# A token's two expert outputs are kept by expert number, and the lower ones are gathered once seven experts' tiles are stored

## The chip, the cores and the metric

The kernel runs on one core of one Trainium2 chip. The metric is the device time of one execution in microseconds (us). TensorE is PE, VectorE is DVE, ScalarE is ACT, GpSimd is POOL and SyncE is SP below.

## The reference

The program is a stack of four layers on 2048 tokens of 256 features, each an attention block and a feed-forward block, both added to x through a gate. Two of the four feed-forward blocks (layers 1 and 2, counted from 0) are mixtures of eight experts of which each token takes two:

```
# layer 1 (hidden 1024); layer 2 the same with hidden 512, its own normalisation, and a residual x inside
w, ind = top_k(x_flat @ Wr, 2);  w = softmax(w)
out = sum over e of combine[:, e] * (gelu(x_flat @ W1[e] + b1[e]) @ W2[e] + b2[e])
x = x + tanh(g_ffn[l]) * out
```

So a token's result in such a block is the weighted sum of two expert outputs, and it doesn't matter which of the two is added first.

Counted by the reference's own routing with its inputs, rounded up to tiles of 128 rows, the eight experts need 6, 6, 4, 5, 2, 6, 4, 3 tiles in layer 1 and 6, 4, 7, 4, 3, 4, 4, 4 in layer 2. Seven experts are 33 and 32 tiles, all eight are 36 in both layers.

## The kernel before

The tokens of an expert layer are routed (`route`, L2042 to L2050) and a plan is made (`plan`, from L2053): DVE works out for each of the 4096 pairs of token and choice a row in a list sorted by expert, in which each expert begins on a tile of 128 rows. `pos[:, m, t]` holds the row for choice m (0 is the better of the two by score, 1 the second) of the 16 token tiles t; `gt[:, 6]` and `gt[:, 7]` hold the weights of choice 0 and 1. `upto_e` holds how many tiles there are up to and with each expert.

`sparse` then runs NT = 39 tiles, the most that can be needed; those past the last real one are computed too and nobody reads them. The tiles are unrolled as turns on PE, ACT and DVE. In a turn PE transposes the tile's tokens (L1059), multiplies into the hidden layer (L1069), transposes that (L1081) and multiplies out (L1089). DVE's part is the low halves of the operands (L2171, L2173, L2187), the bias into PSUM (L2181) and the copy of the output to `yo` (L2196). SP stores `yo` into `ys_sorted` in DRAM (L501, two buffers, semaphores `ys_out[0]` and `ys_out[1]` for even and odd tiles) and loads later tiles (L497). POOL loads and splits the weights of experts 2 to 7 (L686, L689; a small operation at L697 stands behind each wait for an expert's tiles) and gathers the tokens of the tiles from DRAM with indirect DMAs (L702): 8, 10, 16 and 5 of them.

When POOL has split the last expert it waits for the stores of all 39 tiles, and then issues 32 gathers (L736), one for each token tile t and choice m, in the order t = 0 m = 0, t = 0 m = 1, t = 1 m = 0 and so on. The gather k goes into `yg[:, k, :]` (32 rows of `wslot`), and its landing is told by semaphore `yg_in[k % 8]`; from k = 8 on each waits until DVE has added gather k - 8.

DVE, after its last turn, does `keys_low` (L1826) of token group 0 of the next layer, and then for every pair of token tiles four additions to x (L2223), and after each four token tiles (a group) the statistics (L1659), variances (L1670, L1673), `keys_low` of the next group (or `queries`, L1841, after the last) and `group_scales` (L1687 to L1692). ACT normalises the group from that (L1318); PE transposes it (L757) and multiplies it into the queries (L798). Meanwhile PE makes keys and values of the next layer from the context (L772, L779), which need no x. ACT splits keys (L1299) and queries (L1337); SP stores both to `qk_parts` in DRAM and POOL loads them as `stack`. The next layer's attention begins with the first L869 on PE.

SP's `load_ternary`, in the queue between the key and query stores of layer 3, waits for 24 of the 32 additions of layer 2.

Of the kernel before, what the change touches and what calls it, by code (L numbers as in the profile page):

```python
# [28 lines left out]
I32 = mybir.dt.int32  # L29
U32 = mybir.dt.uint32  # L30
ALU = mybir.AluOpType
# [66 lines left out]
def build(nc, io, upto=8):  # L98

    ctx = ExitStack()  # L100
    with ctx:
# [36 lines left out]
        upto_e = sb("upto_e", [1, 8], I32)  # L138
        gone = sb("gone", [P, 2])
# [235 lines left out]
        def added(k):  # L375

            return k // 4 * 4 + (1, 3, 2, 4)[k % 4]

# [10 lines left out]
        def _(sp):  # L389
# [25 lines left out]
            def load_ternary():  # L415

                sp.wait_ge(y_done[2], 24)
# [114 lines left out]
        def _(pool):  # L532
# [55 lines left out]
            for l in lo_l:  # L588
# [86 lines left out]
                if l in (1, 2) and ffn(l):  # L675
# [55 lines left out]
                    for p in range(2):  # L731
                        pool.wait_ge(ys_out[p], 16 * ((NT + 1 - p) // 2) * l)
                    for k in range(FED[l]):
                        if k >= 8:
                            pool.wait_ge(y_done[l], added(k - 8))
                        nc.gpsimd.indirect_dma_start(yg[:, k, :], None, ys,  # L736
                                                     bass.IndirectOffsetOnAxis(pos[:, k % 2, k // 2:k // 2 + 1], 0)
                                                     ).then_inc(yg_in[k % 8], 16)
# [3 lines left out]
        def _(pe):  # L742
# [291 lines left out]
            def sparse(l):  # L1034
# [63 lines left out]
                pe.wait_ge(route_v[l], ROUTE + 3)  # L1098
# [554 lines left out]
        def _(dve):  # L1653
# [398 lines left out]

            def plan(l):  # L2053
# [8 lines left out]
                tt, ts = nc.vector.tensor_tensor, nc.vector.tensor_scalar  # L2062
                for m in range(2):
                    nc.vector.tensor_tensor(eq[:, m], iotas[:, 0:8].unsqueeze(1).broadcast_to([P, TILES, 8]),
                                            gt[:, m, :].unsqueeze(2).broadcast_to([P, TILES, 8]), ALU.is_equal
                                            ).then_inc(route_v[l], 1)
# [3 lines left out]
                assert k == ROUTE + 3  # L2070
# [69 lines left out]
                for e in range(8):  # L2140
                    if e == 0:
                        then(ts(tile_e[:, 0, :], iotas[:, 0:NT], escan[:, es, 0:1], None, ALU.is_ge))
                    else:
# [10 lines left out]
                ts(upto_e[:], upto[0:1], 1.0 + (NT + 1) * (l - 1), None, ALU.add).then_inc(tables, 1)  # L2154
# [3 lines left out]
                                               ALU.mult, ALU.add).then_inc(idx_done, 1)  # L2158

            def sparse(l):  # L2160
# [53 lines left out]
                keys_low(l + 1, 0)  # L2214
                if l == 2:
                    dve.wait_ge(ln_x, 1)
                for t in range(0, TILES, 2):
                    for n in range(4):
                        at, k = t + n % 2, 2 * (t + n % 2) + n // 2
                        dve.wait_ge(yg_in[k % 8], 16 * (FED[l] // 8 * (l - 1) + k // 8 + 1))  # L2220
                        if n >= 2:
# [243 lines left out]
```

## Time and profile before

| | us |
|---|---|
| median of 3 runs | 1683.18 (1678.93 to 1683.19) |
| profiled execution's own time | 1668.3 |
| its span | 1666.5 |

| engine | busy us | share of the span | instructions |
|---|---|---|---|
| PE matmul | 1334.2 | 80% | 9463 |
| DVE | 986.3 | 59% | 2697 |
| ACT | 861.1 | 52% | 1708 |
| POOL | 660.4 | 40% | 707 |

The profile names a line of the kernel as L and its number. A timeline row gives the start and the length of a piece of work in us, the engine, the line, the operation, what it writes and reads, how many instructions are merged, and in square brackets how long the engine was idle before it and what ended that. "remote" in such brackets is a signal of which the profile finds no sender just before; "issue" is idle time in which nothing that the profile shows was waited for. The granted TensorE clock is given as a share of full speed.

### The profile page before, as it was taken

The page shows a single profiled execution, that of the slowest core. Times are in us where ns is not written, and L with a number is a line of the kernel's source. Part 1 is how long each engine was busy: PE and PEld are TensorE (multiplying, and loading weights), DVE is VectorE, ACT ScalarE, POOL GpSimd, SP SyncE. Part 2 cuts the span into 40 slices and gives each one's busy share as a digit, 9 for nine tenths or more (in the row PEclk, how much of TensorE's full clock was granted, in tenths as well). Part 3 has the DMA queues.
Part 4 walks back from the last instruction along what each step waited for, and adds up shares of the span by engine and source line. Part 5 has one row for each costly group of instructions (what it writes and reads, how often), then busy time and mean ns, then how long its engine had stood idle before and what let it go on. Part 6 is the DMA issues. An engine that isn't in the chain of part 4 may idle for free.

```text
span 1666.5 us, 29096 instructions
## 1 busy us (share of the span) xinstructions
PE 1334.2 (80%) x9463; PEld 958.9 (58%) x9490; DVE 986.3 (59%) x2697; ACT 861.1 (52%) x1708; POOL 660.4 (40%) x707
## 2 busy tenths in 40 slices
PE   1489769987998497999995699846799867995986
PEld 1255459954555386999973356525688534554433
DVE  7479763336876632333335488672355446876797
ACT  2257644434885243555533388533456333885564
POOL 5574340014730377448025473017643444633000
PEclk9999979997999698999997799967799986998998
DMA  9997110079942134353134996113553469840001
GB/s 303 260 172 105 30 65 1 1 221 198 134 62 83 42 126 133 122 207 110 39 101 149 249 125 88 34 55 113 162 189 106 150 194 173 128 67 1 0 14 38
DMA packets 143790, 189.63 MB, mean 114 GB/s; under 512 B 21808, under 2 KB 110256, under 8 KB 143600
## 3 DMA queue, kind: packets, MB, share of 16 engines
q0 software_dynamic: 79264, 103.35, 32.3%
q1 hardware_dynamic: 64384, 84.41, 15.1%
q8 instruction: 85, 1.39, 0.4%
q14 instruction: 57, 0.47, 0.1%
HBM read 128.96 MB, written 50.99 MB: 108 GB/s over the span
## 4 chain that ended last, share of the span: by engine, by line
PE 56%; DVE 14%; DMA 8%; issue 7%; ACT 7%; POOL 4%; another core or an unknown queue 4%; ACTq 1%; SPq 0%; DVEq 0%; POOLq 0%
PE PS L1089 9%; PE PS L1069 9%; PE PS L923 7%; PE PS L869 6%; PE PS L896 3%; PE PS L1081 3%; DMA stack<-mt 3%; DVE nm L1897 2%; PE PS L906 2%; DMA qk_parts<-q_parts 1%; PE PS L960 1%; PE PS L972 1%; DMA wslot<-ys_sorted,pos 1%; DVE xng L1783 1%
## 5 line engine op out<-in xcount | busy, mean ns | idle before, releaser
L1897 DVE TENSOR_REDUCE nm<-PS 128x2 f32<-128x512 f32 x384 | 251.5, 679 | 52.5 <-PE PS L869 52.5
L1089 PE MATMUL PS<-weights,hh 128*128 x936 | 190.4, 293 | 21.8 <-issue 18.2
L869 PE MATMUL PS<-stack 48*128 48x256 f32 x1024 | 142.4, 360 | 53.5 <-DVE nm L1893 20.5
L1069 PE MATMUL PS<-weights,xh 128*128 x468 | 172.8, 424 | 15.4 <-issue 6.8
L1089 PEld LDWEIGHTS PS<-weights,hh 128*128 128x128 f32 x936 | 153.0, 193 | 23.1 <-issue 22.7
L1391 ACT ACTIVATE probs<-PS 128x512 f32<-128x512 f32 x256 | 139.0, 595 | 51.2 <-PE PS L896 23.2
L869 PEld LDWEIGHTS PS<-stack 48*128 48x128 f32 x1024 | 85.7, 207 | 137.7 <-issue 58.9
L586 POOL DMA_DIRECT2D stack<-mt x128 | 71.3, 557 | 220.4 <-ACT mt L1400 218.0
L1391 ACT ACTIVATE xng<-PS 128x512 f32<-128x512 f32 x256 | 139.0, 595 | 34.3 <-PE PS L896 15.3
L1512 ACT ACTIVATE hh<-PS 128x512 fp32r<-128x512 f32 x117 | 65.8, 596 | 155.5 <-PE PS L1081 130.9
L1089 PE MATMUL PS<-weights,hl 128*128 x468 | 133.4, 285 | 1.1 <-issue 1.1
L896 PE MATMUL PS<-stack 49*128 49x256 f32 x1024 | 113.1, 299 | 9.5 <-DMA stack<-mt 6.7
L736 POOL DMA_INDIRECT wslot<-ys_sorted,pos x64 | 61.9, 967 | 147.1 <-DMA ys_sorted<-yo 113.2
L1893 DVE CUSTOM_DVE_ANT_0 PS<-PS,wslot 128x256 f32<-128x256 f32 x256 | 101.4, 450 | 28.5 <-DMA iotas<-iotas_dram 16.6
L1069 PEld LDWEIGHTS PS<-weights,xh 128*128 128x128 f32 x468 | 92.2, 197 | 41.6 <-issue 23.0
L896 PEld LDWEIGHTS PS<-stack 49*128 49x128 f32 x1024 | 85.2, 199 | 18.9 <-issue 10.2
L1069 PE MATMUL PS<-weights,xl 128*128 x234 | 95.3, 407 | 0.3 <-issue 0.2
L1502 ACT ACTIVATE PS<-bb 128x512 f32 x117 | 67.2, 596 | 53.6 <-issue 53.0
L565 POOL DMA_DIRECT2D stack<-qk_parts x128 | 68.6, 536 | 60.1 <-DMA qk_parts<-q_parts 46.7
L1089 PEld LDWEIGHTS PS<-weights,hl 128*128 128x128 f32 x468 | 90.9, 194 | 1.3 <-issue 1.3
L686 POOL TENSOR_TENSOR weights<-weights,zero 128x4096 fp32r<-128x4096 f32 (+1 forms) x12 | 63.7, 5304 | 64.6 <-DMA weights<-W_dram 64.5
L2187 DVE TENSOR_TENSOR hl<-PS,hh 128x512 fp32r<-128x512 f32 x117 | 76.6, 682 | 18.1 <-issue 10.8
(309 smaller groups left out, 3092.1 us busy)
## 6 DMA issues: line engine op xcount, KB each, us to landing
stack<-qk_parts POOLq DMA_DIRECT2D x128, 256.0 KB, 4.0
qk_parts<-stack SPq DMA_DIRECT2D x32, 512.0 KB
qk_parts<-q_parts SPq DMA_DIRECT2D x32, 512.0 KB, 7.9
stack<-qk_parts POOLq DMA_DIRECT2D x128, 128.0 KB, 3.6
weights<-W_dram POOLq DMA_DIRECT2D x12, 1024.0 KB, 8.1
ys_sorted<-yo SPq DMA_DIRECT2D x78, 128.0 KB
wide<-ctxT_dram SPq DMA_DIRECT2D x16, 512.0 KB, 7.0
weights<-W_dram POOLq DMA_DIRECT2D x12, 512.0 KB, 5.5
```

What stands on the lines that cost most here:

```text
L565: nc.gpsimd.dma_start(rows(first, 1), part[0:DH]).then_inc(stack_in[b % SLOTS], 16)
L586: nc.gpsimd.dma_start(stack[MAXROW:MAXROW + 65:64, b % SLOTS, 0, c:c + 2, :].rearrange("p c n -> p (c n)"), mt[:, j % 4, :]).then_inc(row_ ...
L869: mm = pe.matmul(PS[:, (2 * t + h) % 3, qt * S:(qt + 1) * S], q[rows, qt * P:(qt + 1) * P], kk[rows], start=True, stop=True)
L896: mm = pe.matmul(PS[:, 3 + (2 * t + h) % 3, kt * S:(kt + 1) * S], kk[rows, kt * P:(kt + 1) * P], q[rows], start=(l > 0 or kt == 0), stop=( ...
L923: mm = pe.matmul(PS[32 * strip:32 * strip + 32, 6, 0:S], vpad[:, 2 * b + kt, (DH + 1) * head:(DH + 1) * head + 32], probs_at(t, h)[:, kt * ...
L1069: add = lambda x, w: pe.matmul(PS[:, hid_bank(p) + h, :], x[:, p, c, :], w, start=False, stop=True, skip_group_check=True)
L1089: add = lambda x, w: pe.matmul(o, x, w, start=False, stop=True, skip_group_check=True)
L1391: nc.scalar.activation(probs_at(t, h), PS[:, 3 + (2 * t + h) % 3, :], ACT.Exp, scale=SCALE).then_inc(exp_done, 1)
L1502: nc.scalar.activation(PS[:, hid_bank(p) + h, :], bb[:, ds(off + (D + h * 512), 512)], ACT.Identity).then_inc(pre_done, 1)
L1893: ins = nc.vector.tensor_tensor_reduce(ps, ps, mask_b[:, b, 0, row], -1.0, -MASKED * 4, ALU.add, ALU.min, nm[:, j % 2, at + qt:at + qt + 1])
L1897: nc.vector.tensor_reduce(nm[:, j % 2, at:at + 2], PS[:, (2 * t + h) % 3, :].rearrange("p (q n) -> p q n", q=2), AX.X, ALU.max, negate=Tru ...
L2187: nc.vector.tensor_tensor(hl[:, at].rearrange("p j t -> p (j t)"), PS[:, 3 + h, :], hh[:, at].rearrange("p j t -> p (j t)").bitcast(F32), ...
```

## The change

DVE sorts a token's two choices by expert number instead of by score: `pos[:, 0]` is the row of the lower expert number and `pos[:, 1]` that of the higher, by two operations more in `plan`. A new function `by_expert`, after DVE's turn 4, orders the weights the same way (8 small operations) and writes four further numbers into `upto_e` (5 small operations): the counts of stores of even and odd tiles up to expert 6 and up to expert 7. POOL waits by these numbers, read into a register, instead of for all 39 stores: it issues the 16 lower gathers when the tiles of experts 0 to 6 are stored, and the 16 upper gathers when those of expert 7 are. It no longer waits for DVE's additions. The landing of four gathers is told by one semaphore. DVE adds the 16 lower ones first (eight, then `keys_low` of group 0, then eight), and then by group of four token tiles the upper ones, the statistics and the rest. `load_ternary` waits for 28 additions, which are again all but those of the last group.

```diff
@@ -135,8 +135,8 @@
         table = sb("table", [1, 3, NT], I32)
-        upto_e = sb("upto_e", [1, 8], I32)
-        gone = sb("gone", [P, 2])
+        upto_e = sb("upto_e", [1, 12], I32)
+        gone = sb("gone", [P, 5])
         iotas = sb("iotas", [P, P])
@@ -372,10 +372,6 @@
-        def added(k):
-            return k // 4 * 4 + (1, 3, 2, 4)[k % 4]
         def xn_slot(u, g):
@@ -414,7 +410,7 @@
-                sp.wait_ge(y_done[2], 24)
+                sp.wait_ge(y_done[2], TILES + 12)
                 sp.dma_start(wslot[:, 0, 0:2048].rearrange("p (c h) -> p c h", c=KC),
@@ -728,14 +724,16 @@
                     pool.wait_ge(placed, l)
-                    for p in range(2):
-                        pool.wait_ge(ys_out[p], 16 * ((NT + 1 - p) // 2) * l)
-                    for k in range(FED[l]):
-                        if k >= 8:
-                            pool.wait_ge(y_done[l], added(k - 8))
-                        nc.gpsimd.indirect_dma_start(yg[:, k, :], None, ys,
-                                                     bass.IndirectOffsetOnAxis(pos[:, k % 2, k // 2:k // 2 + 1], 0)
-                                                     ).then_inc(yg_in[k % 8], 16)
+                    pool.wait_ge(placed, 2 * l)
+                    for m in range(2):
+                        for p in range(2):
+                            at = 8 + 2 * p + m
+                            pool.wait_ge(ys_out[p], pool.value_load(upto_e[0:1, at:at + 1], min_val=16, max_val=16 * (NT + 1)))
+                            nc.gpsimd.tensor_tensor(gone[:, 1 + 2 * m + p:2 + 2 * m + p], zero[:], zero[:], ALU.add)
+                        for t in range(TILES):
+                            nc.gpsimd.indirect_dma_start(yg[:, 2 * t + m, :], None, ys,
+                                                         bass.IndirectOffsetOnAxis(pos[:, m, t:t + 1], 0)
+                                                         ).then_inc(yg_in[GROUPS * m + t // 4], 16)
@@ -1095,7 +1093,7 @@
-                pe.wait_ge(route_v[l], ROUTE + 3)
+                pe.wait_ge(route_v[l], ROUTE + 5)
                 every = picked[:].rearrange("p t e -> p (t e)")
@@ -2050,6 +2048,8 @@
+            planned = {}
             def plan(l):
@@ -2060,14 +2060,18 @@
                 tt, ts = nc.vector.tensor_tensor, nc.vector.tensor_scalar
+                tt(gt[:, 8, :], gt[:, 0, :], gt[:, 1, :], ALU.min).then_inc(route_v[l], 1)
+                tt(gt[:, 9, :], gt[:, 0, :], gt[:, 1, :], ALU.max).then_inc(route_v[l], 1)
+                k += 2
+                dve.wait_ge(route_v[l], k)
                 for m in range(2):
                     nc.vector.tensor_tensor(eq[:, m], iotas[:, 0:8].unsqueeze(1).broadcast_to([P, TILES, 8]),
-                                            gt[:, m, :].unsqueeze(2).broadcast_to([P, TILES, 8]), ALU.is_equal
+                                            gt[:, 8 + m, :].unsqueeze(2).broadcast_to([P, TILES, 8]), ALU.is_equal
                                             ).then_inc(route_v[l], 1)
...
                 then(tt(picked[:], eq[:, 0], eq[:, 1], ALU.add))
-                assert k == ROUTE + 3
+                assert k == ROUTE + 5
@@ -2151,11 +2155,45 @@
                 ts(table[0:1, 2, :], spot[0:1], float(BIAS), None, ALU.mult)
-                ts(upto_e[:], upto[0:1], 1.0 + (NT + 1) * (l - 1), None, ALU.add).then_inc(tables, 1)
+                ts(upto_e[:, 0:8], upto[0:1], 1.0 + (NT + 1) * (l - 1), None, ALU.add).then_inc(tables, 1)
                 dve.wait_ge(idx_mm, 2 * l)
...
                                                ALU.mult, ALU.add).then_inc(idx_done, 1)
+                planned[l] = k
+            def by_expert(l):
+                k = planned[l]
+                def then(ins):
+                    nonlocal k
+                    k += 1
+                    ins.then_inc(route_v[l], 1)
+                    dve.wait_ge(route_v[l], k)
+                tt, ts = nc.vector.tensor_tensor, nc.vector.tensor_scalar
+                upto, odd, even = escan[0:1, 1, 6:8], escan[0:1, 2, 6:8], escan[0:1, 3, 6:8]
+                then(ts(odd, upto, 0.5, -0.25, ALU.mult, ALU.add))
+                then(ts(odd, odd, MAGIC, -MAGIC, ALU.add, ALU.add))
+                then(tt(even, upto, odd, ALU.subtract))
+                ts(upto_e[:, 8:10], even, 16.0, 16.0 * ((NT + 1) // 2) * (l - 1), ALU.mult, ALU.add)
+                ts(upto_e[:, 10:12], odd, 16.0, 16.0 * (NT // 2) * (l - 1), ALU.mult, ALU.add).then_inc(placed, 1)
+                g = lambda n: gt[:, n, :]
+                tt(g(10), g(0), g(1), ALU.is_gt).then_inc(route_v[l], 1)
+                k += 1
+                then(tt(g(11), g(0), g(1), ALU.is_lt))
+                for n, (a, b) in enumerate(((6, 11), (7, 10), (6, 10), (7, 11))):
+                    ins = tt(g(12 + n), g(a), g(b), ALU.mult)
+                then(ins)
+                tt(g(6), g(12), g(13), ALU.add)
+                then(tt(g(7), g(14), g(15), ALU.add))
+            def add_slot(l, m, t):
+                dve.wait_ge(yg_in[GROUPS * m + t // 4], 64 * l)
+                nc.vector.scalar_tensor_tensor(x_res[:, t, :], yg[:, 2 * t + m, :], gt[:, 6 + m, t:t + 1], x_res[:, t, :],
+                                               ALU.mult, ALU.add).then_inc(y_done[l], 1)
@@ -2211,30 +2249,28 @@
                     turn(i)
-                keys_low(l + 1, 0)
+                    if i == 4:
+                        by_expert(l)
                 if l == 2:
                     dve.wait_ge(ln_x, 1)
-                for t in range(0, TILES, 2):
-                    for n in range(4):
-                        at, k = t + n % 2, 2 * (t + n % 2) + n // 2
-                        dve.wait_ge(yg_in[k % 8], 16 * (FED[l] // 8 * (l - 1) + k // 8 + 1))
-                        if n >= 2:
-                            dve.wait_ge(y_done[l], 2 * t + n - 1)
-                        nc.vector.scalar_tensor_tensor(x_res[:, at, :], yg[:, k, :], gt[:, 6 + n // 2, at:at + 1], x_res[:, at, :],
-                                                       ALU.mult, ALU.add).then_inc(y_done[l], 1)
-                    if t % 4:
-                        g = t // 4
-                        stats(2 * l + 2, t - 2)
-                        stats(2 * l + 2, t - 1)
-                        dve.wait_ge(y_done[l], 2 * t + 4)
+                for t in range(TILES // 2):
+                    add_slot(l, 0, t)
+                keys_low(l + 1, 0)
+                for t in range(TILES // 2, TILES):
+                    add_slot(l, 0, t)
+                for g in range(GROUPS):
+                    dve.wait_ge(y_done[l], TILES)
+                    for t in range(4 * g, 4 * g + 4):
+                        add_slot(l, 1, t)
+                    for t in range(4 * g, 4 * g + 4):
+                        dve.wait_ge(y_done[l], TILES + t + 1)
                         stats(2 * l + 2, t)
-                        stats(2 * l + 2, t + 1)
-                        group_variances(2 * l + 2, g)
-                        if g + 1 < GROUPS:
-                            keys_low(l + 1, g + 1)
-                        else:
-                            queries(l + 1, 0)
-                        group_scales(2 * l + 2, g)
+                    group_variances(2 * l + 2, g)
+                    if g + 1 < GROUPS:
+                        keys_low(l + 1, g + 1)
+                    else:
+                        queries(l + 1, 0)
+                    group_scales(2 * l + 2, g)
                 queries(l + 1, 1)
```

## Rows read from the trace of the kernel before

**Rows 1.** The page, fifth part: the gathers (count, busy us, mean ns, idle us before).
```profile
L736 POOL DMA_INDIRECT wslot<-ys_sorted,pos x64 | 61.9, 967 | 147.1 <-DMA ys_sorted<-yo 113.2
```

**Rows 2.** Timeline of PE: the first attention matmuls of layers 2 and 3.
```profile
938.99 0.50 PE L869 MATMUL PS<-stack 48*128 48x256 f32 x4 [2.50 <-DVE q_parts L1841]
...
1387.20 0.80 PE L869 MATMUL PS<-stack 48*128 48x256 f32 x4 [5.31 <-DVE q_parts L1841]
```

**Rows 3.** Timeline of DVE: output copies, tiles 32, 33, 38 (layer 1), 31, 38 (layer 2).
```profile
820.63 0.42 DVE L2196 COPY yo<-PS 128x256 f32<-128x256 f32 x1 [1.69 <-PE PS L1089]
...
827.36 0.42 DVE L2196 COPY yo<-PS 128x256 f32<-128x256 f32 x1 [1.70 <-PE PS L1089]
...
859.71 0.42 DVE L2196 COPY yo<-PS 128x256 f32<-128x256 f32 x1 [3.31 <-PE PS L1089]
...
1281.64 0.41 DVE L2196 COPY yo<-PS 128x256 f32<-128x256 f32 x1
...
1307.66 0.42 DVE L2196 COPY yo<-PS 128x256 f32<-128x256 f32 x1 [1.87 <-PE PS L1089]
```

**Rows 4.** Timeline of POOL: first, 25th and last of layer 1's 32 gathers.
```profile
862.74 1.04 POOL L736 DMA_INDIRECT wslot<-ys_sorted,pos  x1 [72.61 <-DMA ys_sorted<-yo]
...
900.96 0.94 POOL L736 DMA_INDIRECT wslot<-ys_sorted,pos  x1 [8.10 <-DVE x_res L2223]
...
909.70 1.07 POOL L736 DMA_INDIRECT wslot<-ys_sorted,pos  x1 [0.30 <-DVE x_res L2223]
```

**Rows 5.** Chain of work that ended last, 860 to 940 us (start, us, what).
```profile
881.85 14.81 another core or an unknown queue
```

**Rows 6.** Timeline of DVE: group 2 of layer 1's tail, the last scales of both tails.
```profile
900.20 3.26 DVE L2223 SCALAR_TENSOR_TENSOR x_res<-wslot,gt,x_res 128x256 f32<-128x256 f32 x8
903.38 1.40 DVE L1659 BATCH_NORM_STATS2 st<-x_res 128x6 f32<-128x256 f32 x4
...
908.44 0.20 DVE L1692 SCALAR_TENSOR_TENSOR sml<-mv,sml 128x4 f32<-128x4 f32 x1
...
919.09 0.16 DVE L1692 SCALAR_TENSOR_TENSOR sml<-mv,sml 128x4 f32<-128x4 f32 x1
...
1371.26 0.16 DVE L1692 SCALAR_TENSOR_TENSOR sml<-mv,sml 128x4 f32<-128x4 f32 x1
```

**Rows 7.** Timeline of ACT: its waits of over 5.5 us for a signal without a sender.
```profile
589.61 1.09 ACT L1512 ACTIVATE hh<-PS 128x512 fp32r<-128x512 f32 x2 [5.54 <-remote]
...
634.55 0.60 ACT L1507 ACTIVATE hn<-PS 128x512 f32<-128x512 f32 x1 [9.30 <-remote]
...
896.68 1.09 ACT L1299 ACTIVATE stack<-PS 128x512 fp32r<-128x512 f32 x2 [14.83 <-remote]
...
1173.07 0.60 ACT L1512 ACTIVATE hh<-PS 128x512 fp32r<-128x512 f32 x1 [13.67 <-remote]
...
1343.93 1.26 ACT L1299 ACTIVATE stack<-PS,cols 128x512 fp32r<-128x512 f32 x2 [14.30 <-remote]
```

**Rows 8.** Timeline of POOL: gathers of expert inputs, which begin or end a burst.
```profile
563.12 1.06 POOL L702 DMA_INDIRECT xg<-x_tokens,idx  x1 [34.70 <-issue]
...
613.84 1.03 POOL L702 DMA_INDIRECT xng<-x_tokens,idx  x1
...
632.69 0.95 POOL L702 DMA_INDIRECT late<-x_tokens,idx  x1 [0.30 <-issue]
...
1154.88 1.02 POOL L702 DMA_INDIRECT xng<-x_tokens,idx  x1 [0.16 <-issue]
```

**Rows 9.** Timeline of PE: token transposes of two successive tiles of layer 1.
```profile
619.78 0.38 PE L1059 MATMUL PS<-ident,wide 128*128 128x128 f32 x2
...
642.01 0.38 PE L1059 MATMUL PS<-ident,xg 128*128 128x128 f32 x2
```

**Rows 10.** Busy time by stretch: PE, PEld, DVE, ACT, POOL, clock, DMA share, GB/s.
```profile
620.00:638.00 18.00, 6.50 (x35) 4.64 (x34) 0.82 (x3) 3.62 (x7) 11.42 (x14) 0.70 0.32 90
```

**Rows 11.** Timeline of DVE: a small operation of the plan.
```profile
1103.77 0.17 DVE L2093 TENSOR_SCALAR escan<-escan 128x8 f32<-128x8 f32 x1
```

## The prediction

> **What bounds the kernel now.** I read the page first, its fifth part. The 64 gathers of expert outputs stand there with 147.1 us of idle time of POOL before them, most of it for the stores of output tiles [rows 1]: POOL has nothing to do for the last 72.6 us of layer 1's tiles, and then has 32 gathers in a row [rows 4]. So I looked at the two tails, from the copy of the last tile's output on DVE to the first attention matmul on PE. Layer 1: 859.71 to 938.99, 79.3 us [rows 2, 3]. Layer 2: 1307.66 to 1387.20, 79.5 us [rows 2, 3]. The feed-forward blocks of the other layers are not touched.
>
> What is in a tail? The gathers are issued every 1.25 us and run from 862.74 to 910.77, 48.0 us, of which 8.1 are a pause before the 25th, in which POOL waits for DVE's additions [rows 4]. Behind the pause stands a piece of 14.81 us from 881.85 in which the chain finds no sender [rows 5]; ACT is the engine that waits there, for 14.83 us [rows 7]. When the last gather has landed, DVE ends the last group at 919.25, and 19.7 us remain to the first matmul of the attention. In layer 2 that rest is 1371.42 to 1387.20, 15.8 us [rows 2, 6]. So three things make a tail: the gathers, a freeze near their end, and a closing part.
>
> **The freeze** deserves a look, for it isn't tied to the tails. ACT waits for a signal without a sender 13.67 us up to 1173.07 and 9.30 us up to 634.55, both among the tiles [rows 7]. In both places POOL has begun 16 gathers of expert inputs, at 613.84 and 1154.88 [rows 8]. In the first, PE's token transpose, which follows the tiles' pitch of 6.73 us (827.36 less 820.63) [rows 3], comes 22.2 us after the one before, a slip of 15.5 us [rows 9]. The freeze ends some 3 us after the last gather's 633.64 [rows 8]. The burst of 563.12 was 18 gathers long and froze only near its end, for 5.54 us [rows 7, 8]; that of 862.74 ran 19 us before its freeze [rows 4, 5].
>
> **The change part by part.** From the tile counts, in layer 1 the lower gathers may start when tile 32 is stored and the upper ones after tile 35; in layer 2 after tiles 31 and 35; tile 35 is out three pitches after tile 32 there and four (of 3.72 us, 26.02 by 7) after tile 31 here [rows 3]. The copies of tiles 32 and 31 are at 820.63 and 1281.64 [rows 3]; the last store takes from 860.13 to the 862.74 at which POOL starts, 2.6 us [rows 3, 4]. So the lower bursts start near 823.6 and 1284.6 and take 16 x 1.25 = 20 us. The upper ones could start near 843.7 and 1304.7 and end near 864 and 1325, and land a few us later. POOL had been idle there.
>
> The tail that is then left has no gather in it and goes by DVE. Eight additions take 3.26 us [rows 6], so 16 lower ones 6.5, with 1.3 for `keys_low`: 7.8 us. A group costs four additions, 1.6, and what stood from 903.38 to 908.64, 5.3 [rows 6]: 6.9, four times 27.6. By the time of the additions the upper rows have landed (group 0 wants them 8 us into the tail). PE's key passes and ACT's roots lie beside this; I allow 3 us for where they don't, an estimate between 0 and the 5.3 of one group's own work. With 0.4 for the copy and the closing 19.7 and 15.8 the tails are 58.5 and 54.6 us. That is 20.8 and 24.9 less: 45.7 us together, the freeze of each tail included.
>
> What it adds. `plan` gets two small operations and one wait on the way to the first tile, 0.17 us each and 0.04 between [rows 11]: 0.4 a layer, on the path. `by_expert` is 13 such operations, 2.7 us of DVE between turns 4 and 5. DVE is idle for half of a turn, but its low half of the hidden layer is due within about 0.4 us of PE's need, so up to 2.3 us of it show, once per layer; bounds 0 and 2.7. POOL's register reads and its four small operations (`gone`) lie in its idle time. The gathers now share DRAM and the DMA engines with the loads and stores of tiles; the bounds are 0 and the 12.5 to 15.5 of a freeze, and apart from the freeze I take 1 us a layer. Together 7 us. Behind POOL's new waits stand only the clearing of `vpad`, the next weights and the stack loads, which came after the gathers before too. DVE waits for four landings at a time in place of one, which costs nothing when all have landed; if that cover is gone, up to 3 x 1.25 us. SP's `load_ternary` waits for the same group as before, and the query stores behind it are not due earlier. Larger tables and `value_load` of four numbers: nothing.
>
> Sum without any new freeze: -45.7 + 7 = -39 us. With a freeze in the new places, its price goes off again. I take 8 us a layer, 16 in all: between the 5.54 of the burst that began with POOL at rest and the 13.67 of one that began right behind a split [rows 7, 8]. The new lower bursts begin with POOL at rest, and 20 us is just about as long as the tail's burst ran unharmed. That gives -23. Against the profiled execution's own 1668.3 us it is 1645; against the median, which is 14.9 above it, 1660.
>
> **Weighed against the Trainium skill.** The gathers among the tiles keep the 0.95 and 0.30 of the tails: 613.84 to 633.64 is 19.8 us for 16, with DVE copying to and from PSUM all the while [rows 8]. "SBUF — State Buffer" (the section "SBUF: two separate sides") warns that a DVE operation in a two-port mode holds the port pair it shares with GpSimd, so that descriptors of GpSimd's DMAs aren't written, and gives some 3100 ns in place of 620 ns for one; as an estimate from that page a burst of 16 would last 50 us, run past the last tile and leave nothing gained. The row decides for 20 us. In the freeze the DMA engines were at 0.32 of their time [rows 10]. "DMA: Bandwidth & Descriptors" (the section "SWDGE vs HWDGE vs iDMA") says that an engine goes round its queues in turn; by that rule other transfers lose only turns in a burst, and the sum would be that without a freeze. The trace disagrees as far as signals go, whatever holds them.
>
> **The rivals.**
> 1. No freeze in the tiles: -39, 1644 us. For it: the long tail burst did no harm for 19 us. Against: both bursts of 16 among tiles froze.
> 2. One full freeze a layer, 15.5 and 12.5 [rows 9, 7]: -39 + 28 = -11, 1672 us.
> 3. Slower: a full freeze in both bursts of each layer. The lower one holds PE before the last real tiles are out, so that the upper one starts later, some 859 and 1312, and runs beside the three tiles that nobody reads, which PE must still do before the tail. Its freeze lasts until 3 us after its end, so the last tile ends near 890 in place of 860 and near 1335 in place of 1308: 57 us of slips, -39 + 57 = +18, 1701 us. It decides from 39 us of slips on. For it: four of the five long bursts froze for 9 us or more [rows 7]. Against: the burst at 563.12 [rows 8], and that a slip late in the burst falls into the tail, where DVE has adding to do.
> 4. The change doesn't do what it says, because the tail is held by something else (the key passes or the query stores): within 5 us of 1683. The closing part of 10 to 20 us speaks for a part of that, but 48 us of gathers are too long for it.
>
> **How the numbers follow.** Forecast 1660, own range 1650 to 1668, 0.32. Rival 1: 0.15 (1640 to 1650). Rival 2: 0.18 (1668 to 1680). Rival 3: 0.27 (1688 to 1710). Rival 4: 0.08. A difference of 0.3%, 5 us, is about what a measurement of this kernel can tell from none. Faster by more: 0.32, 0.15 and two thirds of 0.18, 0.59. Within: the rest of rival 2 and rival 4, 0.14. Slower: 0.27. The range 1640 to 1702 leaves out some 0.05 below and 0.12 above.
>
> **What would show it.** The lower gathers near 824 and 1285 and the upper ones 20 us later; no wait of DVE's additions for landings; tails of 55 to 60 us; the last `yo` copy at its old place plus some 4 us for the first part and plus the freeze for the rest. PE's token transposes among tiles 33 to 38, at 6.73 and 3.7 us, show a freeze directly. The prediction is wrong if these slip by over 20 us a layer, or if the tails stay over 65 us.

## The result, and the profile after

The change makes the kernel slower: 1703.86 us (median of 10 runs, 1695.89 to 1709.18) against 1677.08 us for the kernel before on the same chip (10 runs, 1667.83 to 1683.19), a ratio of 1.0164 with a 95% interval of 1.0132 to 1.0196. The profiled execution took 1706.86 us, its span is 1705.1 us, 38.6 us more than the span before. The prediction said 1660 us and faster; what came is its rival 3 (1701 us), with its mechanism. That the number comes so near is in part luck: rival 3 forecast 18 us more than the kernel before, and 26.8 came, on medians of which the earlier one is 6 us below the 1683 that it started from.

The first reading is the one that the prediction asked for: the copies of the output tiles on DVE (start, length in us; in brackets the idle time before and what ended it). They are tiles 32, 33, 34, 35, 36, 37 and 38 of layer 1, and then tiles 31, 33, 34 and 38 of layer 2.

```profile
835.55 0.42 DVE L2234 COPY yo<-PS 128x256 f32<-128x256 f32 x1 [1.69 <-PE PS L1087]
842.36 0.42 DVE L2234 COPY yo<-PS 128x256 f32<-128x256 f32 x1 [1.77 <-PE PS L1087]
863.25 0.41 DVE L2234 COPY yo<-PS 128x256 f32<-128x256 f32 x1
870.91 0.42 DVE L2234 COPY yo<-PS 128x256 f32<-128x256 f32 x1 [1.71 <-PE PS L1087]
880.78 0.42 DVE L2234 COPY yo<-PS 128x256 f32<-128x256 f32 x1 [4.77 <-remote]
896.66 0.42 DVE L2234 COPY yo<-PS 128x256 f32<-128x256 f32 x1 [6.08 <-PE PS L1087]
905.09 0.42 DVE L2234 COPY yo<-PS 128x256 f32<-128x256 f32 x1 [4.77 <-PE PS L1087]
...
1311.40 0.41 DVE L2234 COPY yo<-PS 128x256 f32<-128x256 f32 x1
...
1326.18 0.42 DVE L2234 COPY yo<-PS 128x256 f32<-128x256 f32 x1 [6.61 <-remote]
1338.71 0.41 DVE L2234 COPY yo<-PS 128x256 f32<-128x256 f32 x1
...
1369.98 0.42 DVE L2234 COPY yo<-PS 128x256 f32<-128x256 f32 x1 [10.72 <-remote]
```

Before, tile 38 of layer 1 was copied 39.1 us after tile 32, and tile 38 of layer 2 26.0 us after tile 31 [rows 3]. Now it is 69.5 and 58.6 us: the tiles slip by 30.5 and 32.6 us, 63.0 together. Tile 34 alone comes 20.9 us after tile 33 in place of 6.7. POOL's timeline has the gathers beside it (the end of the wait for the lower rows' stores, the first and last lower gather, the two waits for the upper rows' stores, the first and last upper gather):

```profile
838.29 0.20 POOL L732 TENSOR_TENSOR gone<-zero 128x1 f32<-128x1 f32 x1 [31.75 <-DMA ys_sorted<-yo]
...
839.53 1.03 POOL L734 DMA_INDIRECT wslot<-ys_sorted,pos  x1 [0.47 <-issue]
...
858.45 0.95 POOL L734 DMA_INDIRECT wslot<-ys_sorted,pos  x1 [0.31 <-issue]
865.43 0.19 POOL L732 TENSOR_TENSOR gone<-zero 128x1 f32<-128x1 f32 x1 [6.03 <-DMA ys_sorted<-yo]
873.10 0.20 POOL L732 TENSOR_TENSOR gone<-zero 128x1 f32<-128x1 f32 x1 [7.48 <-DMA ys_sorted<-yo]
873.58 0.96 POOL L734 DMA_INDIRECT wslot<-ys_sorted,pos  x1 [0.29 <-issue]
...
892.37 0.94 POOL L734 DMA_INDIRECT wslot<-ys_sorted,pos  x1 [0.30 <-issue]
```

The lower burst runs from 839.53 to 859.40. The hold (the prediction's freeze) begins some 5 us after the burst does, with ACT's first wait for a signal without a sender from 844.46 on, and its last such wait ends at 862.43, 3 us after the burst. PE's work for tile 34 lies inside it. Tile 35, whose store the upper gathers wait for, comes late with tile 34. So POOL gets to the upper gathers at 873.58; at the undisturbed pitch that would have been near 860, right behind the lower ones. They now run beside tiles 36 to 38, which nobody reads and which PE must still finish. Both the chain of work that ended last (start, us, what) and ACT's timeline show the hold as waits for signals with no sender just before:

```profile
851.00 9.97 another core or an unknown queue
```
```profile
861.00 0.60 ACT L1505 ACTIVATE hn<-PS 128x512 f32<-128x512 f32 x1 [10.00 <-remote]
```

PE had begun the last multiplication that this wait of ACT is for at 845.48 and taken 0.39 us for it; ACT goes on at 861.00. But signals from one engine to another are not all that is late. The four transposes of each half of a tile stand on PE in one row with no wait between them, and eight take 1.03 us at 842.09; in the hold they come singly, with gaps before them (ahead of the first the kernel has waits, between the four it has none):

```profile
853.23 0.37 PE L1079 MATMUL PS<-ident,hn 128*128 128x128 f32 x1 [1.15 <-issue]
855.33 0.37 PE L1079 MATMUL PS<-ident,hn 128*128 128x128 f32 x1 [1.73 <-issue]
856.05 0.37 PE L1079 MATMUL PS<-ident,hn 128*128 128x128 f32 x1 [0.35 <-issue]
858.17 0.37 PE L1079 MATMUL PS<-ident,hn 128*128 128x128 f32 x1 [1.75 <-issue]
```

The same gaps stand on PE in the hold at 623 to 637 us of the kernel before. "The hold of signals" is therefore short for what is seen: from one step to the next, PE and ACT are late, with a signal of another engine between the steps or without one. No run tells late signals from engines that step late by themselves.

The stretch of 833 to 866 us in the view by stretch (busy us and count of PE, PE's weight loads, DVE, ACT, POOL; granted clock, DMA share, GB/s) has no engine and no DMA at its limit. The granted clock is 1.00 from 836 to 839 and 0.53 from 852 to 863, where PE is busy for 2.8 of 11 us, and the next tile's 12 multiplications into the hidden layer take 4.30 us in place of 2.76, so that a hold costs a little more than its waits:

```profile
833.00:866.00 33.00, 21.82 (x127) 18.18 (x127) 7.68 (x18) 9.83 (x20) 15.87 (x19) 0.80 0.30 88
```

The tails, on the other hand, did what the sum said. PE's first attention matmuls:

```profile
962.72 0.51 PE L867 MATMUL PS<-stack 48*128 48x256 f32 x4 [2.50 <-DVE q_parts L1839]
...
1426.86 0.80 PE L867 MATMUL PS<-stack 48*128 48x256 f32 x4 [3.51 <-DMA stack<-qk_parts]
```

905.09 to 962.72 is 57.6 us and 1369.98 to 1426.86 is 56.9 us, where there were 79.3 and 79.5 [rows 2, 3]: 44.3 us less together. With 63.0 us of slips the changed part is 18.7 us longer. The other 19.9 us of the 38.6 lie elsewhere: 9.0 before tile 0 of layer 1 (copied at 598.51, before at 589.55), 6.0 between its tiles 0 and 32, 4.8 between tiles 0 and 31 of layer 2, 1.2 between the layers, and 1.1 less behind the last tail. The first need not be the change's: in an experiment below that touches nothing ahead of tile 0 (before_spaced) that copy is at 598.79, and over all kernels here it lies between 589.6 and 599.8, in no order with what was changed. Of the second an experiment finds 5.0 us.

### The profile page after: what moved, and what is told of

Its sections match the earlier page's. It is cut to its first block, busy times and chain, and to the rows that moved or that the text cites. A ratio compares the mean times of both kernels' runs of the same rounds, so it can differ in the third digit from the quotient of the medians.

```text
span 1705.1 us, 29128 instructions
## 1 busy us (share of the span) xinstructions
PE 1339.4 (79%) x9463; PEld 967.8 (57%) x9490; DVE 993.3 (58%) x2727; ACT 863.5 (51%) x1708; POOL 662.1 (39%) x715
## 4 chain that ended last, share of the span: by engine, by line
PE 53%; DVE 13%; issue 9%; DMA 9%; ACT 7%; another core or an unknown queue 5%; POOL 3%; ACTq 1%; SPq 0%; DVEq 0%; POOLq 0%
PE PS L1087 8%; PE PS L1067 7%; PE PS L921 7%; PE PS L867 5%; DMA stack<-mt 3%; PE PS L894 3%; PE PS L1079 2%; DMA qk_parts<-q_parts 2%; PE PS L770 2%; DVE nm L1895 2%; PE PS L904 2%; PE PS L777 1%; PE PS L958 1%; DVE act L2382 1%
## 5 line engine op out<-in xcount | busy, mean ns | idle before, releaser
L1087 PE MATMUL PS<-weights,hh 128*128 x936 | 199.0, 302 | 66.3 <-DVE hl L2225 45.2
L1087 PEld LDWEIGHTS PS<-weights,hh 128*128 128x128 f32 x936 | 159.8, 202 | 71.6 <-issue 71.0
L1087 PE MATMUL PS<-weights,hl 128*128 x468 | 137.2, 293 | 1.7 <-issue 1.7
L2234 DVE COPY yo<-PS 128x256 f32<-128x256 f32 x78 | 32.9, 421 | 118.2 <-PE PS L1087 66.1
L1087 PEld LDWEIGHTS PS<-weights,hl 128*128 128x128 f32 x468 | 94.8, 203 | 0.5 <-issue 0.5
```

The source lines that it names most:

```text
L1087: add = lambda x, w: pe.matmul(o, x, w, start=False, stop=True, skip_group_check=True)
```

## The experiments

All ratios are to the kernel before on the same chip. The table has every kernel that was run. The slips are read from the copies of tiles 33 to 38 of layer 1 (32.4 us apart before) and 31 to 38 of layer 2 (26.0 us), the tails as above; all in us from one profiled execution each.

| kernel | ratio (95% interval) | slips, layers 1 and 2 | tails, layers 1 and 2 |
|---|---|---|---|
| before | 1 | 0, 0 | 79.3, 79.5 |
| the change | 1.0164 (1.0132 to 1.0196) | 30.4, 32.6 | 57.6, 56.9 |
| late | 1.0185 (1.0122 to 1.0248) | 0, 0 | 87.6, 86.7 |
| lower_early | 1.0062 (1.0037 to 1.0087) | 15.0, 17.8 | 59.8, 56.7 |
| few | 0.9944 (0.9918 to 0.9969) | 2.8, 3.5 | 57.9, 65.8 |
| direct | 0.9819 (0.9767 to 0.9871) | 0, 0 | 57.4, 54.2 |
| eight | 1.0064 (1.0035 to 1.0092) | 15.6, 19.1 | 61.1, 57.7 |
| spaced | 0.9923 (0.9896 to 0.9951) | 0, 0 | 58.9, 71.6 |
| brief | 0.9941 (0.9913 to 0.9970) | 12.3, 10.1 | 58.2, 55.1 |
| before_spaced | 1.0231 (1.0192 to 1.0269) | 0, 0 | 93.9, 90.7 |
| inputs_few | 0.9877 (0.9840 to 0.9914) | 0, 0 | 78.2, 75.6 |
| few_both | 0.9831 (0.9791 to 0.9872) | 2.8, 3.4 | 57.6, 64.8 |
| plan_late | 0.9848 (0.9794 to 0.9901) | 3.4, 4.2 | 57.6, 64.2 |
| both_spaced | 0.9792 (0.9752 to 0.9832) | 0, 0 | 59.8, 73.7 |
| plan_30 | 0.9786 (0.9748 to 0.9824) | 3.7, 5.0 | 57.4, 64.4 |
| spaced_30 | 0.9714 (0.9677 to 0.9751) | 0, 0 | 59.7, 65.3 |

### When the gathers start: late and lower_early

In `late` both series wait for all 39 stores, as before; in `lower_early` only the upper one does.

```diff
-                            at = 8 + 2 * p + m
-                            pool.wait_ge(ys_out[p], pool.value_load(upto_e[0:1, at:at + 1], ...))
-                            nc.gpsimd.tensor_tensor(gone[...], zero[:], zero[:], ALU.add)
+                            pool.wait_ge(ys_out[p], 16 * ((NT + 1 - p) // 2) * l)
```

> As the changed kernel, but both series of 16 gathers wait for the stores of all 39 tiles, as the kernel before does; the choices stay ordered by expert and the five plus eight small operations stay. Theory A (the early gathers freeze the tiles that run beside them): the tiles 33 to 38 are back at 39.1 and 26.0 us per layer, the tails are near the old 79 us, ratio to before 0.995 to 1.010. Theory B (the order by expert and by_expert's work cost the time): ratio stays at 1.012 or more, and tiles 4 and 5 of each layer show it.

> As the changed kernel, but only the lower gathers are early; the upper ones wait for the stores of all 39 tiles. Theory A: one freeze a layer among the tiles goes (of about 15 us each), tiles 33 to 38 slip by 12 to 17 us in place of 30, the tails grow from 58 us to 60 to 70: ratio 1.000 to 1.010. Theory B: no different from the changed kernel, 1.016. If the tiles still slip by 30 us, the upper burst wasn't part of it.

Without early gathers the slips are gone, and with one early series half of them remain. In layer 1 of `lower_early` tile 34 comes 20.3 us after tile 33 (838.68 and 859.02), tile 35 another 8.1 us later, and then the pitch is the old one. So it is the bursts, each for itself, that hold the tiles.

The ratio of `late`, 1.0185, is not that of theory A, which stopped at 1.010: the slips came out as A said, the time as B did. Three things stand in its profile. The copy of tile 0 comes 7.5 us later than in the kernel before; the stretches up to tiles 32 and 31 are 5.5 and 3.2 us longer, with 4.7 us at tiles 4 and 5 of layer 1, where B looked for them; and its tails are 8.3 and 7.2 us longer. It issues its 32 gathers in one row of 40.9 us, by expert number, so that group 0 is complete with the 20th and not with the 8th. Beside the row there is a hold as in the tails before, on ACT and on PE's key passes (the first and last gather, then the waits):

```profile
875.71 1.03 POOL L732 DMA_INDIRECT wslot<-ys_sorted,pos  x1 [70.94 <-DMA ys_sorted<-yo]
...
915.70 0.95 POOL L732 DMA_INDIRECT wslot<-ys_sorted,pos  x1 [0.30 <-issue]
```
```profile
917.80 1.09 ACT L1303 ACTIVATE vpad<-PS 128x512 f32<-128x512 f32 x2 [10.93 <-remote]
```
```profile
907.98 5.64 PE L768 MATMUL PS<-wide,wproj 128*128 128x512 f32 x8 [8.18 <-issue]
```

Without the early start the change costs time. How much of the 8 us is the order and how much the longer row was not told apart.

### What holds the signals: direct, few, eight, spaced and brief

`direct` has POOL copy 128 successive rows with an ordinary DMA where the change gathers: the same bytes, from the same queue, at the same places. The rows added to x are then not the tokens' own.

```diff
-                            nc.gpsimd.indirect_dma_start(yg[:, 2 * t + m, :], None, ys, ...
+                            nc.gpsimd.dma_start(yg[:, 2 * t + m, :], ys[P * (2 * t + m):P * (2 * t + m + 1), :]
```

> As the changed kernel, but each gather is replaced by POOL's plain DMA of 128 successive rows, as many bytes in rows of the same 1 KB, so what is added to x is not the tokens' own rows. Theory A3 (it is the indirect form that freezes): no slips, tails of 58 us, ratio 0.975 to 0.985. Theory A4 (any such series of 1 KB rows from POOL's queue does): slips of 10 us or more a layer, ratio 1.00 to 1.02.

No slip at all, although POOL issues faster: 16 of them in 8.49 us.

```profile
830.42 8.49 POOL L734 DMA_DIRECT2D wslot<-ys_sorted  x16 [0.26 <-issue]
```

So neither the bytes nor the queue do it; it is the gathers. `direct` changed two things at once, the form of the DMA and the rows, which are successive in DRAM and not scattered; which of the two matters was not tested. `few` lets POOL wait after every fourth gather until the four have landed:

```diff
                                                          ).then_inc(yg_in[GROUPS * m + t // 4], 16)
+                            if t % 4 == 3:
+                                pool.wait_ge(yg_in[GROUPS * m + t // 4], 64 * l)
```

> As the changed kernel, but after each four gathers POOL waits until those four have landed, so that never more than four are under way. Theory A1 (a freeze wants a backlog of gathers, since the bursts of five of the kernel before never froze): no slip of the tiles 33 to 38 over 3 us a layer, a series of 16 takes 30 to 40 us in place of 20, ratio 0.985 to 0.995. Theory A2 (the time that gathers are being issued is what counts, whatever the backlog): slips as in the changed kernel, ratio 1.01 to 1.03.

The change is then 0.6% faster than the kernel before. The 16 gathers of a series take 30 us in place of 20 (833.34 to 862.97 in layer 1), and the tiles lose 3 us a layer. The stretch of layer 1's lower series, to be set beside the one of the change above: PE is busy for 0.91 of it where it was 0.66, with more DMA traffic, not less.

```profile
833.00:871.00 38.00, 34.72 (x236) 32.11 (x234) 12.82 (x29) 14.58 (x29) 18.89 (x22) 0.96 0.39 119
```

Is it that gathers are under way without a wait for their landing, or that they come too fast? `eight` waits only after every eighth; `spaced` never waits, and has five small operations of POOL after each gather.

```diff
+                            for n in range(5):
+                                at = 5 + 5 * (TILES * m + t) + n
+                                nc.gpsimd.tensor_tensor(gone[:, at:at + 1], zero[:], zero[:], ALU.add)
```

> The change with its gathers in eights, each eight waiting until the last has landed. If what holds the signals up is a backlog that only builds up over more than eight gathers (10 us), no tile from 33 to 38 slips by over 3 us and the ratio is that of fours, 0.994, or a little better. If the hold begins with the third or fourth gather and lasts until the row of gathers ends, each eight costs some 6 to 8 us, two eights a series: slips of 12 to 16 us a series while tiles run, ratio 1.01 to 1.015.

> The change with five small operations on POOL behind each gather and no wait for landings: a gather every 2.4 to 2.8 us in place of every 1.25. If the rate at which gathers are issued is what holds the signals up, tiles 33 to 38 do not slip, a series takes some 40 us and the ratio is that of fours, 0.994. If it is that gathers are under way with no wait for their landing, or that POOL is busy at all, the slips are those of the change or longer, 25 to 40 us a layer, ratio 1.015 to 1.03.

Spaced gathers do no harm, though nothing waits for any landing. The rows of POOL (a gather, the five small operations, the next gather) give 1.9 us from gather to gather, less than the 2.4 to 2.8 expected:

```profile
834.87 0.96 POOL L734 DMA_INDIRECT wslot<-ys_sorted,pos  x1 [0.15 <-issue]
835.85 0.77 POOL L739 TENSOR_TENSOR gone<-zero 128x1 f32<-128x1 f32 x5
836.76 0.96 POOL L734 DMA_INDIRECT wslot<-ys_sorted,pos  x1
```

`eight` lies between: 4 to 5 us lost for each eight, less than the 6 to 8 expected and clearly more than in fours, and its ratio of 1.006 lies between the two that were expected. That fits a backlog which begins with the first few gathers and is worked off in each pause; it was not seen itself. `brief` has two small operations in place of five:

> The change with two small operations on POOL behind each gather in place of five: a gather every 1.4 to 1.5 us. If the signals are held up because the gathers come faster than something drains them, and that something needs nearly the 1.9 us of five operations, tiles 33 to 38 still slip by 10 us or more a layer: ratio 1.00 to 1.01. If any other operation of POOL between two gathers lets the signals through, or the limit lies just above 1.25 us, no slips: ratio 0.985 to 0.99, since the series are 15 us shorter than with five.

```profile
836.30 0.96 POOL L734 DMA_INDIRECT wslot<-ys_sorted,pos  x1 [0.15 <-issue]
...
837.77 0.96 POOL L734 DMA_INDIRECT wslot<-ys_sorted,pos  x1 [0.15 <-issue]
```

A gather every 1.47 us still costs 12.3 and 10.1 us. So the slips are 30.4 and 32.6 us with a gather every 1.25 us, 12.3 and 10.1 at 1.47 and none at 1.90: it is the rate, and an operation between two gathers is no cure by itself. The 16 gathers of `few` come to 1.9 us each as well, their waits counted in. The ratio, 0.994, is lower than expected for such slips, since the series end earlier than with five and layer 2's tail is 55.1 us in place of 71.6.

`before_spaced` puts the five operations behind the 32 gathers of the kernel before:

> The kernel before with five small operations of POOL behind each of its 32 gathers of the tail, and nothing of the change. Theory 'the rate of the gathers makes the hold, the place of the gathers makes the tail': no 14 us wait of ACT and PE in the tail any more, but 32 gathers of 1.9 us are 61 us in place of 48, so that a tail is 85 to 92 us in place of 79: ratio 1.007 to 1.015. Rival 'the tail of the kernel before goes by the hold': tails of 70 us, ratio 0.99.

ACT has no wait for a signal without a sender in its first tail any more, where 14.83 us stood [rows 7], and yet the tails are 14.6 and 11.1 us longer. The mechanism is the expected one, the price is over it: 93.9 and 90.7 us where 85 to 92 were expected, and a ratio of 1.0231 for 1.007 to 1.015. In the profiled execution the tails are 25.7 us of that; another 9.2 us stand before the first tile, where this kernel differs in nothing. In the tail the gathers themselves are the path; slower ones pay only where they run beside tiles.

### The bursts that were there before: inputs_few and few_both

The kernel before has bursts of 16 gathers of its own, of expert inputs, among tiles 4 and 5 of both layers [rows 8, 9]. `inputs_few` is the kernel before with these in fours, `few_both` the change with both kinds in fours.

```diff
                             gather(i, home(i)).then_inc(late_in[n], 16)
+                            if n == 1 and (i - LATE[n]) % 4 == 3:
+                                pool.wait_ge(late_in[n], 16 * ((LATE[n + 1] - LATE[n]) * (l - 1) + i - LATE[n] + 1))
```

> The kernel before with the 16 gathers of expert inputs in fours and nothing of the change. Theory 'a long series holds up the signals': tile 5 of layer 1 no longer comes 21.2 us after tile 4, and tiles 4 and 5 of layer 2 not 23.5 us after tile 3; 20 us less, ratio 0.988; the tails stay near 79 us. Rival 'they wait for the data': ratio 1.00 or above.

> The gathers of the change in fours, each four waiting until the last has landed, and the burst of 16 gathers of expert inputs behind the split of expert 2 in fours as well. Theory 'a long series of gathers with no pause holds up the signals between the engines, wherever it stands': the copies of tiles 4 and 5 of layer 1 come together within 20 us in place of 31 to 33, in layer 2 within 14 us in place of 23 to 26, some 20 us less than with the change's gathers alone in fours: ratio to the kernel before near 0.982. Rival 'tiles 4 and 5 wait for the gathered tokens themselves or for the weights': the same 16 us turns, ratio 0.994 or, since the inputs now come later, over it.

Both came as expected. With two lines added the kernel before gains 1.2%. The copies of tiles 3, 4 and 5 of layer 1 in `inputs_few`:

```profile
609.59 0.42 DVE L2198 COPY yo<-PS 128x256 f32<-128x256 f32 x1 [1.67 <-PE PS L1091]
...
616.33 0.42 DVE L2198 COPY yo<-PS 128x256 f32<-128x256 f32 x1 [1.70 <-PE PS L1091]
...
623.04 0.42 DVE L2198 COPY yo<-PS 128x256 f32<-128x256 f32 x1 [1.40 <-PE PS L1091]
```

6.7 us each, where tile 5 had come 21.2 us after tile 4. In `few_both`, however, tile 4 of layer 1 is 11.7 us behind tile 3, 5.0 us late.

### by_expert: plan_late and plan_30

That is `by_expert`, whose 13 operations stand there. Its first operation in `few_both` takes 2.93 us, and POOL's subtraction for expert 2 is the row beside it:

```profile
616.51 2.93 DVE L2181 TENSOR_SCALAR escan<-escan 1x2 f32<-1x2 f32 x1
619.48 0.16 DVE L2182 TENSOR_SCALAR escan<-escan 1x2 f32<-1x2 f32 x1
```
```profile
610.36 9.06 POOL L685 TENSOR_TENSOR weights<-weights 128x4096 fp32r<-128x4096 f32 x1
```

616.51 + 2.93 is 619.44, and 610.36 + 9.06 is 619.42. In the changed kernel it is 620.10 + 2.70 = 622.80 and 613.73 + 9.06 = 622.79. An operation on two numbers ends when POOL has done. DVE's copy from `bb` into PSUM at 616.18, in `few_both`, took its usual 0.43 us. The Trainium skill has a rule for this in "SBUF — State Buffer", section "SBUF: two separate sides": the port pair that DVE shares with GpSimd is an exclusive lock, and whichever starts first, a GpSimd operation or a DVE operation in a two-port mode or with two SBUF inputs, keeps it for its whole instruction. The trace agrees as to the end, to 0.02 us; the mode of DVE's operation is in no row. `plan_late` is `few_both` with the call behind turn 28:

```diff
-                    if i == 4:
+                    if i == 28:
                         by_expert(l)
```

> The change with its gathers and the 16 input gathers in fours, and by_expert moved from behind DVE's turn 4 to behind turn 28. Theory 'its first small operation waits for POOL's 9 us subtraction, with which it ends to the hundredth in each kernel so far': behind turn 28 POOL is idle, the first operation takes 0.15 us, the copy of tile 4 of layer 1 comes 6.7 us after that of tile 3 in place of 11.7, that of tile 28 at most 1 us late: 4 to 5 us less than without the move, ratio 0.980. Rival 'its 13 operations cost the same anywhere': tile 28 comes 5 us late and the ratio is that without the move, 0.983.

The ratio, 0.9848, is no better than that of `few_both`, where 0.980 was expected. Tile 4 was back at 6.7 us, but tile 28 came 5.4 us late in layer 1 and 6.4 in layer 2. That looks like the rival, and isn't: POOL was not idle there, as the expectation had it, but at its last subtraction, in both layers. The first operation and that subtraction in layer 1:

```profile
780.34 3.54 DVE L2181 TENSOR_SCALAR escan<-escan 1x2 f32<-1x2 f32 x1
```
```profile
774.85 9.00 POOL L685 TENSOR_TENSOR weights<-weights 128x4096 fp32r<-128x4096 f32 x1
```

Again 783.88 and 783.85. `plan_30` puts the call behind turn 30, where no subtraction is left:

> The change with its gathers and the 16 input gathers in fours, and by_expert behind DVE's turn 30, where POOL has ended its last subtraction in both layers (783.85 and 1247.52 in the kernel with by_expert behind turn 28, with turn 30 near 804 and 1262). If the first small operation's 3 to 4 us are a wait for POOL's subtraction, it now takes 0.15 us in both layers and the copy of tile 30 comes less than 1 us late in each; tile 4 of layer 1 comes at 6.7 us: ratio near 0.980. If by_expert costs 5 us wherever it stands, tile 30 comes 5 to 6 us late in both layers: 0.984 to 0.986.

```profile
796.47 0.15 DVE L2181 TENSOR_SCALAR escan<-escan 1x2 f32<-1x2 f32 x1
...
1246.73 0.15 DVE L2181 TENSOR_SCALAR escan<-escan 1x2 f32<-1x2 f32 x1
```

0.15 us in both layers, and tile 30 comes 0.7 us late in layer 1 and 1.5 in layer 2. So the 13 operations cost what the prediction allowed for them. Where the call stands behind turn 4 or 28, its first operation waited 2.6 to 6.0 us for POOL in layer 1. In layer 2 of `plan_late` it waited 3.5 us; in layer 2 of `both_spaced` two operations did, 1.7 and 4.2 us, and tile 28 was 8.9 us late.

### Both together: both_spaced and spaced_30

`both_spaced` has five operations behind the change's gathers and behind the 16 input gathers, and `by_expert` behind turn 28; `spaced_30` has it behind turn 30, and three operations for the upper gathers of layer 2.

> The change with five small operations of POOL behind each of its gathers and of the 16 input gathers, and by_expert behind turn 28. Expected from the parts: spaced gathers (0.992), the input burst without a hold (-20 us), by_expert moved (-4 us): 1627 to 1630 beside 1664, ratio 0.978. If spacing does not do for the inputs what waiting did, tiles 4 and 5 slip again and the ratio is 0.99.

> The change with by_expert behind turn 30, the input burst of 16 and the gathers of expert outputs spaced by five small operations, only the upper ones of layer 2 by three, since these gathers outlast the tiles there. By the parts: without by_expert's 6.7 and 8.7 us among the tiles and with the second series of layer 2 some 6 us shorter, 15 to 20 us less than with by_expert behind turn 28 and five operations everywhere (0.979): ratio 0.968 to 0.971. If the shorter spacing brings the hold back, or by_expert costs the same here, 0.975 to 0.98.

`both_spaced` came near its expectation (0.9792 for 0.978). `spaced_30` is the best kernel of this study: 1622.67 us (4 runs, 1617.07 to 1629.24) against 1673.42 for the kernel before (7 runs), just outside its forecast of 0.968 to 0.971. In the change, waits with no sender were 5% of the chain that ended last; here they are gone (the page's fourth part, first of the change, then of `spaced_30`):

```profile
PE 53%; DVE 13%; issue 9%; DMA 9%; ACT 7%; another core or an unknown queue 5%; POOL 3%; ACTq 1%; SPq 0%; DVEq 0%; POOLq 0%
```
```profile
PE 51%; DVE 14%; POOL 12%; DMA 9%; issue 7%; ACT 6%; SPq 0%; POOLq 0%; ACTq 0%; DVEq 0%; another core or an unknown queue 0%
```

POOL's 12%, 3% in the change, are what is left: the spaced gathers outlast the tiles of both layers, and end at 883.9 and 1308.2 where the last tiles are copied at 854.35 and 1272.74. Half of the 12% are these gathers and the small operations behind them.

## Why the prediction was wrong

- What bounds the kernel: right. Gathers, a hold near them and a closing part made the tails.
- The tails: right. 58.5 and 54.6 us were worked out, 57.6 and 56.9 came; 44.3 us saved for 45.7. That is a sum over both: one tail is 0.9 us under its figure, the other 2.3 over.
- The times of the gathers: the lower ones right (4.0 and 2.5 us after the copies of tiles 32 and 31 for the 3.0 worked out); the upper ones 15 and 13 us late, because the hold kept back the tile that they wait for. Rival 3 has this step.
- The step that failed is the price of a hold in the new places: "I take 8 us a layer, 16 in all". It measured 30.4 and 32.6 us a layer, 63 in all. Two choices made it small. It counted one hold a layer where the change has two bursts a layer; and it took its size from the mildest burst, at 563.12, and from the 19 us that the tail's burst ran "unharmed". Neither stands among tiles in full work. Why these two cost less was not tested; that few steps hung on each other there is a reading. The two bursts beside tiles said 15.5 [rows 9] and some 12.5 us (from 13.67 [rows 7]) each; four such bursts are 56 us, near the 57 of rival 3.
- The point from which rival 3 decides, 39 us of slips, lay below four times 12.5. The weight given to it, 0.27, was not what its own rows said.
- The cost of `by_expert`, 0 to 2.7 us a layer: too small in layer 1, where the copy of tile 4 came 5 us late in `few_both`, by a wait for POOL's subtraction. The prediction drew on the Trainium skill ("SBUF — State Buffer", section "SBUF: two separate sides") in one direction only, DVE keeping back the gathers; the trace showed the other.
- The reads of registers, the larger tables, DVE's waits for four landings: nothing was put down for them, and no run separates them. Of the 1 us a layer for shared DMA engines nothing is seen: with ordinary DMAs at the same places the tiles keep their pitch.

## What to carry to other kernels

Work that is moved out of a tail into an idle stretch of its own engine can still stop the others: ask not only whether its engine is idle, but what that work did to its neighbours wherever it already ran, and count every burst at the price of the nearest burst in the same surroundings. Where a burst of gathers is needed beside other work, issue it no faster than the other engines can bear; here 1.90 us from one to the next cost nothing, and the idle engine had the time. In the tail, where nothing but the gathers is waited for, the same spacing costs time. And look for POOL's long operations before a small one of DVE is put on the path, even an operation on two numbers.

## What the runs showed of the hardware

- Indirect gathers of 128 rows of 1 KB, issued every 1.25 us, hold up PE, ACT and DVE while the DMA engines are 0.30 busy. PE's matmuls with no wait between them are late too, by up to 1.8 us each. Beside tiles the hold began 2 to 5 us after the first gather of the change's bursts and ended some 3 us after the last. At 1.47 us a third to two fifths of the slips are left, at 1.90 us nothing, with no wait for landings. Ordinary DMAs of the same size from the same queue every 0.53 us hold up nothing. What the gathers use up was not found; the runs show only that it goes by how fast they follow each other.
- A small SBUF operation of DVE that begins during a subtraction of POOL ends with it, to 0.03 us, in all 14 places where one of `by_expert` did so (eleven in layer 1, where the subtraction takes 9 us, three in layer 2, where POOL's operations take 4.5 and 3.6 us). With POOL idle it takes 0.15 us.
